# Attention with 16-wide heads: products of probabilities and values of two head groups, issued together in every other cycle

## The edit

In layers 2 and 3 (`hd == 16`) TensorE's program asks `finished` for the groups whose products it runs, in place of `behind`. In odd cycles it runs none. In cycle 2 it runs those of groups 0 and 1, and in cycle 0 those of groups 2 and 3 of the element before. All other engines' programs, the buffers and the ring of banks are as they were; so are layers 0 and 1.

```diff
+        def finished(t, par, i):
+
+            if hd != 16:
+                return behind(t, par, i)
+            if i % 2:
+                return []
+            if i:
+                return [(t, par, i - 2), (t, par, i - 1)] if exists(t) else []
+            return [(t - 1, 1 - par, NG - 2), (t - 1, 1 - par, NG - 1)] if exists(t - 1) else []
+
...
                     for i in range(NG):
                         for group in ahead(t, par, i):
                             scores(*group)
-                        for group in behind(t, par, i):
+                        for group in finished(t, par, i):
                             pv(*group)
```

## What the kernel has to compute

```python
def _L3_xattn_ref(q, k, v, mask, Wq, bq, Wk, bk, Wv, bv, Wo, bo):
    B, L, D, H = (4, 512, 256, 16)
    ...
    qh, kh, vh = (_split_heads(qw), _split_heads(kw), _split_heads(vw))
    scores = jnp.einsum('bhqd,bhkd->bhqk', qh, kh) * scale
    scores = scores + mask.astype(scores.dtype) * -1000000000000000.0
    weights = jax.nn.softmax(scores, axis=-1)
    attn = jnp.einsum('bhqk,bhkd->bhqd', weights, vh)
    ...
    return attn @ Wo.T + bo
```

## Baseline

| what | value |
|---|---|
| time, median of 3 runs | 2754.34 us (2754.04 to 2754.36) |
| the profiled execution: its span | 2752.0 us |
| TensorE matmuls busy over the span | 2613.2 us (95%) |
| VectorE, ScalarE, GpSimd busy | 1541.9 us (56%), 1300.6 us (47%), 643.9 us (23%) |
| layer 2's attention, window 1550 to 1650 us | TensorE 96.42, VectorE 79.60, ScalarE 70.67 us of 100 |
| layer 3's attention, window 2150 to 2250 us | TensorE 99.50, VectorE 81.43, ScalarE 75.17 us of 100 |
| granted TensorE clock in these two windows | 1.00 of full speed |

### One profiled run, no edit

How to read it: one execution, slowest core, us unless ns; L and a number is a source line. 1 busy time by engine, 2 the same in 40 slices (tenths; PEclk the granted TensorE clock), 3 DMA queues, 4 the chain that set the end, 5 groups by cost and what they waited for, 6 DMA issues and landing times. The chain is left out here.

```text
span 2752.0 us, 56713 instructions
## 1 busy us (share of the span) xinstructions
PE 2613.2 (95%) x19818; PEld 1982.2 (72%) x19818; DVE 1541.9 (56%) x4177; ACT 1300.6 (47%) x3610; POOL 643.9 (23%) x626
## 2 busy tenths in 40 slices
PE   6999978999999999989899998999998999989998
PEld 4777756666666666656677766999996777768887
DVE  4777856555555555535787874332335888842222
ACT  4777733343434334431577763333335777732222
POOL 0666661000000000000344441222221111113232
PEclk9999989999999999989999998999999999999999
DMA  4000002000000000010000006999992000059996
GB/s 125 18 18 18 12 3 108 13 13 8 13 7 13 7 13 7 1 35 1 15 24 19 24 7 212 333 328 326 329 328 77 24 19 24 7 208 311 304 311 224
DMA packets 91811, 267.57 MB, mean 97 GB/s; under 512 B 25068, under 2 KB 50804, under 8 KB 77268
## 3 DMA queue, kind: packets, MB, share of 16 engines
q1 hardware_dynamic: 74356, 242.53, 25.4%
q0 software_dynamic: 13632, 18.62, 3.2%
q10 hardware_dynamic: 3616, 3.67, 0.4%
HBM read 248.13 MB, written 16.65 MB: 96 GB/s over the span
## 5 line engine op out<-in xcount | busy, mean ns | idle before, releaser
L825 PEld LDWEIGHTS a_full_ps<-ident,a_probs 112*125 112x125 f32 x2688 | 366.8, 189 | 119.4 <-issue 62.5
L1928 PEld LDWEIGHTS m_banks<-m_x_inT,m_w 128*128 128x128 f32 x3824 | 435.1, 192 | 15.2 <-issue 13.5
L1928 PE MATMUL m_banks<-m_x_inT,m_w 128*128 128x128 f32 x3824 | 442.2, 276 | 1.4 <-ACT m_x_inT L1999 0.9
L936 ACT ACTIVATE a_probs<-a_masked,a_negmax 112x375 f32<-112x375 f32 x512 | 305.8, 599 | 282.9 <-DVE a_negmax L1155 282.9
L825 PE MATMUL a_full_ps<-ident,a_probs 112*125 112x112 f32 x2688 | 413.6, 280 | 14.8 <-DVE a_pT L1181 6.1
L1181 DVE COPY a_pT<-a_full_ps 125x448 f32<-125x448 f32 x448 | 276.4, 621 | 217.8 <-PE a_full_ps L825 211.3
L725 PE MATMUL a_full_ps<-attention_room 128*125 128x256 f32 (+1 forms) x960 | 331.3, 474 | 9.8 <-ACT a_qT L926 3.9
L717 PE MATMUL a_full_ps<-attention_room 128*128 128x375 f32 x896 | 324.1, 490 | 13.8 <-PEq L1771 8.6
L1155 DVE CUSTOM_DVE_ANT_0 a_masked<-a_sc_ps,a_mask_add 112x375 f32<-112x375 f32 x512 | 249.6, 543 | 28.6 <-PE a_sc_ps L812 27.7
L843 PEld LDWEIGHTS a_o_ps<-a_pT,a_v 125*32 125x32 f32 (+1 forms) x5376 | 164.9, 118 | 134.2 <-issue 92.0
L936 ACT ACTIVATE a_probs<-a_sc_ps,a_negmax 112x375 f32<-112x375 f32 x384 | 216.9, 576 | 85.0 <-DVE a_negmax L1161 84.8
(11 more groups left out here) (253 smaller groups left out, 3486.1 us busy)
## 6 DMA issues: line engine op xcount, KB each, us to landing
m_w<-in_L2f_w SPq DMA_DIRECT2D x105, 1024.0 KB, 6.5
m_w<-in_L3f_w SPq DMA_DIRECT2D x72, 768.0 KB, 4.6
attention_room<-in_ctxT SPq DMA_DIRECT2D x64, 375.0 KB, 3.1
m_w<-in_L3f_w SPq DMA_DIRECT2D x36, 640.0 KB, 5.4
m_b<-in_L2f_b SPq DMA_DIRECT2D x35, 128.0 KB, 7.8
p_rows<-normed SPq DMA_DIRECT2D x16, 224.0 KB, 6.3
attention_room<-in_L0x_spline_wT SPq DMA_DIRECT2D x1, 2048.0 KB, 10.4
net_room<-in_L1f_w SPq DMA_DIRECT2D x2, 1024.0 KB
```

The source lines that it names most:

```text
L825: mm = pe.transpose(full_ps[0:KT, bank_of["turn", i, k], (j % 4) * S:(j % 4 + 1) * S], probs[:, i % 2, a, t * KT:(t + 1) * KT], ident[0:S, ...
L936: act.activation(probs[:, i % 2, a, 0:SK], src, ACT.Exp, bias=negmax[:, m:m + 1], scale=-1.0 if mask else 1.0, accum_out=rowsum[:, par, n: ...
L1928: mm = pe.matmul(ab_ps[:, (par * FC + f) % RING, i * SLOTS:(i + 1) * SLOTS], w[:, par, c, f * P:(f + 1) * P], x_inT[:, c, :], start=(c == ...
```

## Timing with the edit

About level: a run takes 0.16% more time than it did.

The changed kernel takes 2757.85 us (median of 20 runs, 2756.15 to 2760.60) beside 2753.63 us for the kernel before in the same measurement: a ratio of 1.0016, 95% interval 1.0010 to 1.0022. It is about 4.2 us slower, less than half of the rise that was forecast. The profiled execution spans 2756.8 us, before 2752.0 us.

The account below looks back on a forecast made before the run. TensorE, nearly full in layers 2 and 3, loses time only where order makes it wait. Layer 2's +10 us and layer 3's +2 us gave 2754.3 + 12, trimmed to 2764 us for less overlap at both ends; range 2749 to 2774 us.

Parts of the forecast that it names:

- slower by over 0.2%: Whole kernel: the outcome given the highest chance, 0.58; within 0.2% had 0.22, faster by over 0.2% had 0.2.
- An element of layer 2: Layer 2, four cycles of a batch element: +0.55 +0.55 -0.45 -0 = +0.65 us, over 16 elements +10 us.
- the second block: Even cycles on TensorE: a second block of products makes the heavy cycle grow by about 0.55 us.
- the switch from the products to the transposes: TensorE, products to transposes: two blocks together save one wait of 0.17 us before the next weight load.
- The last cycle of layer 2: Layer 2's last cycle: the value projection still waits for VectorE's copy behind the row maxima, so nothing is saved.
- The second cycle: Layer 2's second cycle: at most 0.45 us saved, between the end of VectorE's copy and the query projection's start.
- Layer 3: Layer 3: ScalarE frees the first bank earlier, most of 0.71 us kept; remainder +0.1 us an element, +2 us.
- The rival that didn't come: Layers 2 and 3: VectorE's copies come early enough, TensorE stays the bound, 18 us back, 2736 us; faster by over 0.2%: 0.2.
- The wait for the output division: Layer 2's second cycle: the block's wait of 0.47 us goes; the rival counted 16 such waits.

## Review

### Why the prediction was right, and where its sizes were off

The forecast was slower, by about 10 us, for layer 2's sake. It went that way and by less: +4.2 us, a ratio of 1.0016. The likeliest outcome by the prediction, slower by over 0.2% (a chance of 0.58), did not come: +0.16% is within 0.2%, which had 0.22. A cycle here is TensorE's work from one start of the scores to the next; a batch element has four, cycles 0 to 3, and the products now stand in pairs in the even ones. Times of cycles and elements are those of the traces.

**The main cause.** In layer 2's odd cycles TensorE can't use the time that the moved products leave, because its next projection needs the PSUM bank of the first transposes, and VectorE copies that bank only behind the row maxima of the new scores. The second block of products makes each even cycle 0.55 to 0.57 us longer (4.52 to 5.07, 5.33 to 5.90 us); the odd cycles give back 0.34 and 0.00 us of a block's 0.71. An element of layer 2 takes 20.97 us in place of 20.19. The change in layer 2 alone made the kernel 9.4 us slower (ratio 1.0036, 1.0022 to 1.0050). When ScalarE copied that bank early in the odd cycles, with as many copies on VectorE as before, the bank was free 2.1 us after the scores in place of 3.3 in the last cycle, the odd cycles fell from 5.0 us to 4.55 and 4.74, and the changed kernel from 2757.85 to 2747.71 us, each measured beside the kernel before (2753.63 and 2753.89 us). With that, the exponentials became what TensorE waits for, 9.4 us in all in a 300 us window.

**Two blocks cost less than twice one.** Forecast as +0.55 us for the second block; measured +0.55 to +0.57 us. One block held TensorE 0.71 us, a pair 1.29 us, so that a pair saves 0.13 us at the switch from the products to the transposes, where the prediction put 0.17. The weight load of the transposes starts only after 0.17 us of idleness, once a pair in place of once a block. The Trainium skill, in "TensorEngine Tiling (Array Packing)", Key Properties, says that a change of the tiling mode drains TensorE. The trace agrees in so far as this idleness of 0.17 us stands at such a change, from 125x32 weights to 112x125; no run here tried the mode by itself.

**The last cycle of layer 2 gives nothing back.** It was forecast so, from the order on VectorE, and the cycle stayed at 5.01 us to the hundredth. The second cycle was to give back 0.45 us at most and gave 0.34. So an element lost 0.78 us where +0.65 was put; since the first and last elements lost less, it was +11.4 us from layer 2's first scores to its last, and not 16 times 0.78.

**Layer 3 was mis-sized, with the wrong sign.** The prediction took +0.1 us an element there, without rows. Measured: -0.11 us, 19.66 to 19.55. ScalarE copies the first round in layer 3 within 2.8 us of the scores, in layer 2 VectorE is done after 3.3 to 3.4 us. Layer 3's odd cycles gave back 0.43 and 0.73 us beside 0.52 and 0.53 us that the even ones grew; the last of them gave back all of its block. That the earlier copy is the reason was shown in layer 2, by the exchange of copies, and not tried in layer 3. The stage lost 2.6 us in the trace; the change in layer 3 alone took 2751.70 us, a ratio of 0.9992 (0.9983 to 1.0001), which is the right size without excluding no change.

**The drain of layer 2 was left out of the sum.** After the last scores the kernel before takes 14.5 us to the layer's store, and TensorE's granted clock falls there to 0.50 of full speed; the changed kernel takes 11.7 us at 1.00. These 2.8 us come back once. The four matmuls of the last output projection take 2.02 us at 0.50 and 1.09 us at 1.00, and the feed-forward behind the drain gains another 0.9 us while the clock before is still low.

The forecast sum was +12 us, trimmed to about +10. Layer 2 up to its last scores is +11.4 where +10 was put, layer 3 -2.6 where +2 was put, the drain -2.8 where nothing was put: +6.0 us in the two stages, and -1.2 outside them, which makes the +4.8 us of the profiled spans.

**The rival that didn't come.** As the strongest way to the other side, the prediction had VectorE catch up in the longer even cycles, so that TensorE stayed the bound and 18 us came back. VectorE did have time to spare, but spent it waiting: in the last cycle it was idle 0.91 us before the row maxima, 0.47 us before the change, because it needs the scores, and these come when TensorE gets there. An engine that waits for its input can't work ahead. The wait for the output division did go, as that rival and the forecast both had it: 6.6 us in all, 14 times, in a 300 us window; 17.2 us of waits for VectorE's copies took its place, where there had been 0.7.

### What to carry to other kernels

Work that seems to sit in the way on the busiest engine may be covering another engine's latency: before moving it, count, from the input that comes last, when the next buffer is freed, and compare that with when the engine would want it. In this kernel a block of 0.71 us moved between cycles cost 0.52 to 0.57 us where it went, every time, and was paid back only down to the next bound where it left: 0.00 to 0.73 us. After such a move the order on the other engines has to be looked at again: the exchange of two copies between VectorE and ScalarE was worth -10 us with the paired products and +18 us without them.

### What was not expected of the hardware

TensorE's granted clock differed in the drain of layer 2, and with it 2.8 us. Where the products ran one block a cycle in layer 2 (the kernel before, the pairing in layer 3 alone, the exchange of copies alone), TensorE was busy 0.72 to 0.75 us in the 2 us that began 2 us after the last scores, and some 4 us later the clock was at 0.50, the lower of the two levels, 1.2 GHz. Where they ran in pairs (the change, the change with the exchange of copies, the pairing in layer 2 alone), it was busy 1.20 to 1.26 us there and kept 1.00, or 2.4 GHz, until the store; the clock fell to 0.50 only behind it, and for a shorter time. That the idleness is the cause was not tried by itself. The Trainium skill, in "TensorE: Matmul & The Clock Gate", What's actually happening, names these two levels and ties the lower one to idleness; the traces agree with the levels (1.00 and 0.50), and here the clock fell after a stretch in which TensorE was partly busy, not wholly idle.
